# Graph attention by pairs of heads over all destinations, in place of four heads over half of them

## The chip, the cores and the metric

The kernel runs on one core of a Trainium2 chip, as one launch. The metric is the device time in microseconds (us) of that core, from launch to end; the median of a few runs is given. A profile is one execution recorded by the hardware profiler; its own time is given beside its span.

## The reference

Four graph layers, each added to a running `x` of 3125 nodes by 128 features, over the same 100000 edges. The second one, the attention, is what the change is about:

```
h = relu(layernorm(x)); h = gat(h, W1, ...); h = elu(h); h = gat(h, W2, ...); h = elu(h); x = x + h

def gat_layer(x, W, att_src, att_dst, bias, src, dst, n):      # 4 heads of 32 features, self-loops added to the edges
    h = (x @ W).reshape(n, H, C)
    a_src = jnp.einsum('nhc,hc->nh', h, att_src);  a_dst = jnp.einsum('nhc,hc->nh', h, att_dst)
    e = jax.nn.leaky_relu(a_src[src] + a_dst[dst], 0.2)
    ex = jnp.exp(e - segment_max(e, dst)[dst])
    alpha = ex / segment_sum(ex, dst)[dst]
    return segment_sum(alpha[:, :, None] * h[src], dst).reshape(n, H * C) + bias
```

## The kernel before

Nodes are padded to 25 tiles of 128 (`NT`, `NPAD` = 3200). An earlier stage counts edges into a dense matrix in device memory, `ac_dram[t][:, 1, :]`: for the 128 sources of tile `t`, how many edges go to each of the 3200 destinations. The attention runs on that matrix, so that it is dense: for a tile of sources (on the partitions), a head and a run of destinations (along the free axis), the weight of source and destination is exp of a leaky sum, times the count.

`phase` opens a stage: its buffers and semaphores, and a block in which each engine has its own instruction list. A stage begins when all engines have left the one before. Inside a stage, engines wait for each other by semaphores that are written out by hand; nothing plans the order.

`gat_layer` (called twice, once for each weight matrix) projects, finds for each source a bound `top` of the scores (the mask stage, `L1216` on), and then calls `gat_half` twice, for destinations 0 to 1599 and 1600 to 3199. I call one such call a part. A part has two stages and a tail in the second of them:

- Front stage (L1353 on): for each head, TensorE makes two rows of scores along the destinations in pieces of 400 columns (L1387 and L1389 into one bank, L1395 into another); DVE's `diag` (L1367) feeds L1389; ScalarE copies the first to `flat` (L1402), DVE makes `steep` from the second (L1375).
- Loop (L1403 on): 100 units, 25 source tiles by 4 heads. For a unit DVE computes `peak` (L1442) into one of four buffers `z`; ScalarE takes the exponential in place (L1428); DVE's `weigh` (L1461) multiplies it with the counts into one of three buffers `p`; TensorE multiplies `p` with the head's features and a block of ones (L1483), 64 output columns, heads alternately in either half of the array's columns, and sums over the source tiles in PSUM. DVE's order is `peak(i+2)`, `weigh(i)`, `peak(i+3)`, `weigh(i+1)` and so on. SyncE loads the counts of a tile (L1421) into one of two buffers. Where a source tile lies among the part's destinations, DVE adds the identity to the counts (L1455), for the self-loops; a half meets 13 such tiles.
- Tail: DVE takes the reciprocal of the sums (L1465, twice), multiplies (L1469, four times on 32 partitions), adds the bias (L1470) and applies elu (L1471 to L1474, the exponential on ScalarE, L1430).

The buffers `z` and `p` lie in `m.h`, `m.acc` and `m.acc2`, which the attention does not need otherwise; `m.x` holds the running `x` all the while. `add_to_x` (L1487) adds the result at the end, on DVE.

Of the kernel before, what the change touches and what calls it, by code (L numbers as in the profile page):

```python
# [12 lines left out]
P = 128  # L13
# [1125 lines left out]
HALF = NPAD // 2  # L1139
PIECE = HALF // 4  # L1140
# [3 lines left out]
def gat_layer(nc, m, weight, att_src, att_dst, bias, first):  # L1144
# [3 lines left out]
    with phase(nc) as (sb0, ps0, sem0, block0):  # L1148
# [192 lines left out]
        for part in range(2):  # L1341
            gat_half(nc, m, part, hw, a_src, b_col, top, att_rep, hwT)


def gat_half(nc, m, part, hw, a_src, b_col, top, att_rep, hwT):

    first = part * HALF
    pieces = [slice(k * PIECE, (k + 1) * PIECE) for k in range(4)]
    acc, acc2, h = (r.rearrange("p t f -> p (t f)") for r in (m.acc[:, :, :], m.acc2[:, :, :], m.h[:, :, :]))
    tiles = range(first // P, -(-(first + HALF) // P))  # L1350
    with phase(nc) as (sb0, ps0, sem0, block0):
        steep, flat = sb0("steep", [P, HEADS, HALF]), sb0("flat", [P, HEADS, HALF])
        with phase(nc) as (sb, ps, sem, block_):  # L1353
            minus = sb("minus", [P, P])
            diag = sb("diag", [P, 2, len(tiles), P])
            psum = ps("rows", [P, 8, 512])
            ready, spread, lowered, lain, raised = sem("ready"), sem("spread"), sem("lowered"), sem("lain"), sem("raised")
            block = block_()

            @block.vector  # L1360
            def _(dve):
                v = nc.vector
                v.memset(minus[:, :], -1.0)

                def turn(k):

                    v.tensor_tensor(diag[:, k % 2, :, :], mid(m.ident[:, :], len(tiles)), bc(top[:, tiles[0]:tiles[-1] + 1, k], P), ALU.mult).then_inc(ready, 1)  # L1367

                turn(0)
                turn(1)  # L1370
                for k in range(HEADS):
                    for n, piece in enumerate(pieces):
                        dve.wait_ge(lain, 4 * k + n + 1)
                        dve.wait_ge(spread, 4 * k + n + 1)
                        v.scalar_tensor_tensor(steep[:, k, piece], psum[:, 4 + n, 0:PIECE], 0.8, flat[:, k, piece], ALU.mult, ALU.add).then_inc(raised, 1)  # L1375
                    if k + 2 < HEADS:
                        turn(k + 2)

            @block.tensor
            def _(pe):  # L1380
                for k in range(HEADS):
                    pe.wait_ge(ready, k + 1)
                    for n, piece in enumerate(pieces):
                        if k:
                            pe.wait_ge(lain, 4 * (k - 1) + n + 1)
                        along = hwT[:, first + piece.start:first + piece.stop]
                        nc.tensor.matmul(psum[:, n, 0:PIECE], att_rep[:, 2, k, :], along, start=True, stop=False)  # L1387
                        from0 = first - tiles[0] * P + piece.start
                        nc.tensor.matmul(psum[:, n, 0:PIECE], minus[:, :], diag[:, k % 2, :, :].rearrange("p t d -> p (t d)")[:, from0:from0 + PIECE],  # L1389
                                         start=False, stop=True).then_inc(lowered, 1)  # L1390
                    for n, piece in enumerate(pieces):
                        if k:
                            pe.wait_ge(raised, 4 * (k - 1) + n + 1)
                        along = hwT[:, first + piece.start:first + piece.stop]
                        nc.tensor.matmul(psum[:, 4 + n, 0:PIECE], att_rep[:, 1, k, :], along, start=True, stop=True).then_inc(spread, 1)  # L1395

            @block.scalar
            def _(act):
                for k in range(HEADS):
                    for n, piece in enumerate(pieces):  # L1400
                        act.wait_ge(lowered, 4 * k + n + 1)
                        nc.scalar.activation(flat[:, k, piece], psum[:, n, 0:PIECE], ACT.Copy).then_inc(lain, 1)  # L1402
        with phase(nc) as (sb, ps, sem, block_):  # L1403
            count = sb("count", [P, 2, HALF])
            z = [h[:, 0:HALF], h[:, HALF:], acc[:, 0:HALF], acc[:, HALF:2 * HALF]]
            p = [acc2[:, 0:HALF], acc2[:, HALF:2 * HALF], sb("p", [P, HALF])[:, :]]
            share = [z[1 + g].rearrange("p (b n) -> p b n", n=PIECE) for g in range(2)]
            psum = ps("sums", [P, 8, 512])
            peaked, exped, owned, weighed, used, d_, floored, ended = (
                sem(n) for n in ("peaked", "exped", "owned", "weighed", "used", "d", "floored", "ended"))  # L1410
            count_in = [sem(f"count_in{k}") for k in range(2)]
            block = block_()
            units = NT * HEADS
            low = m.hT[:, first:first + HALF]

            @block.sync
            def _(sp):
                for t in range(NT):
                    if t >= 2:
                        sp.wait_ge(weighed, HEADS * (t - 1))  # L1420
                    sp.dma_start(count[:, t % 2, :], m.ac_dram[t][:, 1, first:first + HALF]).then_inc(count_in[t % 2], 16)  # L1421

            @block.scalar
            def _(act):
                for i in range(units):
                    t, k = i // HEADS, i % HEADS
                    act.wait_ge(peaked, i + 1)
                    nc.scalar.activation(z[i % 4], z[i % 4], ACT.Exp, bias=a_src[:, 1, t, k:k + 1]).then_inc(exped, 1)  # L1428
                act.wait_ge(floored, 1)
                nc.scalar.activation(z[0], z[0], ACT.Exp).then_inc(ended, 1)  # L1430

            @block.vector
            def _(dve):
                v = nc.vector
                owns = 0

                def peak(i):

                    t, k = i // HEADS, i % HEADS
                    if i >= 4:  # L1440
                        dve.wait_ge(weighed, i - 3)
                    v.scalar_tensor_tensor(z[i % 4], steep[:, k, :], a_src[:, 0, t, k:k + 1], flat[:, k, :], ALU.add, ALU.max).then_inc(peaked, 1)  # L1442
# [3 lines left out]
                for i in range(units):  # L1446
                    t = i // HEADS
                    if i + 2 < units:
                        peak(i + 2)
                    if i % HEADS == 0:  # L1450
                        dve.wait_ge(count_in[t % 2], 16 * (t // 2 + 1))
                        a, b = max(t * P, first), min((t + 1) * P, first + HALF)
                        if a < b:
                            own = count[:, t % 2, a - first:b - first]
                            v.tensor_tensor(own, own, m.ident[:, a - t * P:b - t * P], ALU.add).then_inc(owned, 1)  # L1455
                            owns += 1
                            dve.wait_ge(owned, owns)
                    dve.wait_ge(exped, i + 1)
                    if i >= 3:
                        dve.wait_ge(used, i - 2)  # L1460
                    v.scalar_tensor_tensor(p[i % 3], z[i % 4], FLOOR, count[:, t % 2, :], ALU.min, ALU.mult).then_inc(weighed, 1)  # L1461
                step = Chain(dve, d_)
                dve.wait_ge(used, units)
                for g in range(2):
                    step(v.reciprocal(share[g], psum[:, 4 * g:4 * g + 4, 0:PIECE]))  # L1465
                for k in range(HEADS):
                    base, g = k % 2 * 2 * HC, k // 2
                    sums = psum[base:base + HC, 4 * g:4 * g + 4, 0:PIECE]
                    step(v.tensor_tensor(low[k * HC:(k + 1) * HC, :].rearrange("p (b n) -> p b n", n=PIECE), sums, share[g][base + HC:base + 2 * HC, :, :], ALU.mult))  # L1469
                step(v.tensor_scalar(low, low, b_col[:, 0:1], None, ALU.add))  # L1470
                v.tensor_scalar(z[0], low, 0.0, None, ALU.min).then_inc(floored, 1)  # L1471
                dve.wait_ge(ended, 1)
                step(v.tensor_scalar(z[0], z[0], -1.0, None, ALU.add))
                step(v.scalar_tensor_tensor(low, low, 0.0, z[0], ALU.max, ALU.add))  # L1474

            @block.tensor
            def _(pe):
                for i in range(units):
                    t, k = i // HEADS, i % HEADS
                    base, bank = k % 2 * 2 * HC, k // 2 * 4  # L1480
                    pe.wait_ge(weighed, i + 1)
                    for q, piece in enumerate(pieces):
                        last = nc.tensor.matmul(psum[base:base + 2 * HC, bank + q, 0:PIECE], hw[:, t, k, :], p[i % 3][:, piece], start=t == 0, stop=t == NT - 1)  # L1483
# [3 lines left out]
def add_to_x(nc, m, src):  # L1487
    with phase(nc) as (sb, ps, sem, block_):
        block = block_()

        @block.vector
        def _(dve):
            nc.vector.tensor_tensor(m.x[:, :, :], m.x[:, :, :], src, ALU.add)
# [196 lines left out]
def gnn_kernel(nc, a, out_dram, stop=99):  # L1690
    m = Memory()
    with ExitStack() as ctx:
# [21 lines left out]
        m.mask_dram = dram("mask_dram", [NT, P, NPAD], BF16)  # L1714
        m.tile_dram = dram("tile_dram", [NPP], I32)
# [22 lines left out]
        if stop > 1:  # L1738
            with ExitStack() as middle:
# [4 lines left out]
                flip_nodes(nc, m, m.h, m.hT)  # L1744
# [46 lines left out]
```

## Time and profile before

| what | value |
|---|---|
| median of 3 runs | 8532.89 us (8525.0 to 8533.31) |
| profiled execution | 8571.14 us, span 8569.7 us |
| mean granted TensorE clock, share of full speed | 0.843 |
| busy over the span: TensorE, DVE, ScalarE, GpSimd | 5286.6, 4775.8, 1578.3, 2610.6 us |
| the attention, from the first stage of layer 1 to `x` | about 4018 to 6581 us of the span |

Times in the rows are microseconds from the span's start unless marked ns. PE is TensorE's matmuls, PEld its weight loads, DVE VectorE, ACT ScalarE, POOL GpSimd, SPq SyncE's DMA issues; L1461 is line 1461 of the kernel. A matmul of fp32 shows as two records.

### The profile page before, as it was taken

What the parts mean: (1) busy time and instruction counts of PE and PEld (TensorE: products, weight loads), DVE (VectorE), ACT (ScalarE), POOL (GpSimd) and SP (SyncE); (2) the same over time, 40 slices, a digit from 0 to 9 for tenths busy, and PEclk for the clock granted to TensorE, in tenths of its full rate; (3) what the DMA queues carried; (4) which work ended last, traced back from release to release, by engine and by line L of the source; (5) the groups of instructions that cost most, each with busy time, mean ns of one, the idle gap of its engine ahead of it and who ended that gap; (6) DMA issues with size and microseconds to landing.
All of it is one profiled execution on the core that took longest, in us unless ns stands there. A gap on an engine that the chain in (4) does not pass through costs nothing. (4 is left out here: it accounts for less than half of the span.)

```text
span 8569.7 us, 72483 instructions
## 1 busy us (share of the span) xinstructions
PE 5286.6 (62%) x19576; PEld 3506.1 (41%) x19576; DVE 4775.8 (56%) x6768; ACT 1578.3 (18%) x2964; POOL 2610.6 (30%) x2433
## 2 busy tenths in 40 slices
PE   3301112776986777776987776878685996344445
PEld 1100001555975555555872222852222443233333
DVE  6301112998455666676989898989897002111112
ACT  0000001443012222201224343014343003000000
POOL 0477775000037776670000000000000000666663
PEclk9999999999998988898559998569898998555555
DMA  2000000000233333310531111631111774111111
GB/s 62 6 2 2 2 2 3 7 7 21 77 102 104 111 116 103 108 43 22 163 108 61 35 62 43 186 109 58 39 58 46 280 265 138 43 43 42 43 43 34
DMA packets 412979, 599.17 MB, mean 70 GB/s; under 512 B 85413, under 2 KB 307011, under 8 KB 402955
## 3 DMA queue, kind: packets, MB, share of 16 engines
q1 hardware_dynamic: 334882, 487.35, 17.6%
q0 software_dynamic: 77808, 107.93, 5.1%
q8 instruction: 185, 3.03, 0.1%
q14 instruction: 104, 0.85, 0.0%
HBM read 454.24 MB, written 140.87 MB: 69 GB/s over the span
## 5 line engine op out<-in xcount | busy, mean ns | idle before, releaser
L1014 POOL DMA_INDIRECT ring<-rel_dram,rel_col x782 | 742.6, 950 | 3890.5 <-SPq L71 3417.4
L786 POOL DMA_INDIRECT cells_dram<-rec,place x816 | 864.4, 1059 | 458.1 <-issue 254.5
L1048 PE MATMUL total<-ring,onehot 128*128 x1612 | 570.3, 496 | 681.3 <-issue 671.5
L933 PE MATMUL total<-to,from 128*128 128x256 f32 x2816 | 797.7, 434 | 270.2 <-issue 237.2
L1483 PE MATMUL sums<-acc,hw 128*64 128x400 f32 x2144 | 783.9, 513 | 206.0 <-DVE acc L1461 206.0
L838 POOL DMA_INDIRECT ring<-l_dram,src_pair x600 | 734.1, 1224 | 301.1 <-issue 174.6
L542 PE MATMUL node<-moved,onehot 128*128 128x75 f32 x1584 | 374.4, 415 | 666.8 <-issue 485.0
L1025 DVE TENSOR_SCALAR onehot<-iota,loc_pair 128x128 f32<-128x128 f32 x806 | 180.0, 302 | 1068.7 <-PE total L1048 739.5
L933 PEld LDWEIGHTS total<-to,from 128*128 128x128 f32 x2816 | 575.1, 215 | 457.0 <-issue 374.5
L1048 PEld LDWEIGHTS total<-ring,onehot 128*128 128x128 f32 x1612 | 402.5, 310 | 849.6 <-issue 806.7
L542 PEld LDWEIGHTS node<-moved,onehot 128*128 128x128 f32 x1584 | 354.2, 327 | 699.4 <-issue 494.0
L838 POOL DMA_INDIRECT acc<-l_dram,src_pair x216 | 256.5, 1188 | 1129.6 <-POOLq L71 1047.2
L1483 PEld LDWEIGHTS sums<-acc,hw 128*64 128x64 f32 x2144 | 275.0, 138 | 711.1 <-DVE acc L1461 386.5
L505 ACT ACTIVATE same<-alike,unit 128x128 bf16<-128x128 f32 x800 | 282.3, 377 | 909.2 <-DVE below L407 642.3
L1483 PE MATMUL sums<-p,hw 128*64 128x400 f32 x1056 | 382.9, 505 | 83.4 <-DVE p L1461 83.4
L897 DVE TENSOR_TENSOR acc<-acc,total 128x512 f32 x204 | 140.3, 688 | 500.9 <-issue 206.1
L1580 PE MATMUL total<-strip,xl 128*128 128x512 f32 (+1 forms) x1050 | 403.8, 547 | 1.6 <-ACT xl L1587 1.6
L1428 ACT ACTIVATE acc<-acc,a_src 128x1600 f32<-128x1600 f32 x200 | 326.3, 1631 | 389.7 <-DVE acc L1442 389.7
L1428 ACT ACTIVATE h<-h,a_src 128x1600 f32<-128x1600 f32 x200 | 326.3, 1631 | 381.3 <-DVE h L1442 381.3
L1442 DVE SCALAR_TENSOR_TENSOR h<-steep,a_src,flat 128x1600 f32<-128x1600 f32 x200 | 377.4, 1889 | 1.3 <-PEq L71 1.3
L1442 DVE SCALAR_TENSOR_TENSOR acc<-steep,a_src,flat 128x1600 f32<-128x1600 f32 x200 | 377.8, 1889 | 0.0
L865 ACT ACTIVATE stage<-total 128x1280 f32<-128x1280 f32 x125 | 154.8, 1238 | 1186.7 <-PE total L933 1107.2
(380 smaller groups left out, 8734.1 us busy)
## 6 DMA issues: line engine op xcount, KB each, us to landing
strip<-ac_dram SPq DMA_DIRECT2D x75, 1600.0 KB, 7.4
ac_dram<-stage SPq DMA_DIRECT2D x125, 640.0 KB
count<-ac_dram SPq DMA_DIRECT2D x100, 800.0 KB, 4.3
h<-ac_dram SPq DMA_DIRECT2D x26, 1600.0 KB, 8.2
acc<-ac_dram SPq DMA_DIRECT2D x24, 1600.0 KB, 8.0
lo_row<-lo_dram SPq DMA_DIRECT2D x102, 256.0 KB, 3.3
rel_dram<-rows SPq DMA_DIRECT2D x25, 1024.0 KB, 5.4
mask_dram<-mask SPq DMA_DIRECT2D x25, 800.0 KB, 4.4
```

Of the source, the lines that this page charges most:

```text
L505: nc.scalar.activation(same[:, b, u, :], alike[:, b, u, :], ACT.Relu, bias=unit[:, 0:1], scale=1 / (2 * BIG), accum_out=mates[:, b, u:u + 1])
L542: last = nc.tensor.matmul(psum[:, b, u, 0:3 * NT], onehot[:, b, u, :], moved[:, b, u, :], start=True, stop=True)
L786: pool.indirect_dma_start(m.cells_dram[:, :], bass.IndirectOffsetOnAxis(ap=m.place[:, j:j + 1], axis=0), m.rec[:, j, :], None, bounds_chec ...
L838: pool.indirect_dma_start(fetched_row(j), None, m.l0_dram[:, :], bass.IndirectOffsetOnAxis(ap=m.src_pair[:, j:j + 1], axis=0)).then_inc(fe ...
L933: nc.tensor.matmul(spots[:, at(spot), :].rearrange("p o n -> p (o n)"), from_[:, n % 2, u, :], to[:, n % 2, u, :, :].rearrange("p k d -> p ...
L1014: pool.indirect_dma_start(ring[:, c % SLOTS, :], None, m.rel_dram[:, :], bass.IndirectOffsetOnAxis(ap=m.rel_col[:, c:c + 1], axis=0)).then ...
L1025: last = v.tensor_scalar(onehot[:, j % U, :], m.iota[:, :], m.loc_pair[:, j:j + 1], None, ALU.is_equal)
L1048: last = nc.tensor.matmul(total[:, at(col, D)], onehot[:, j % U, :], rows, start=False, stop=False, skip_group_check=True)
L1428: nc.scalar.activation(z[i % 4], z[i % 4], ACT.Exp, bias=a_src[:, 1, t, k:k + 1]).then_inc(exped, 1)
L1442: v.scalar_tensor_tensor(z[i % 4], steep[:, k, :], a_src[:, 0, t, k:k + 1], flat[:, k, :], ALU.add, ALU.max).then_inc(peaked, 1)
L1483: last = nc.tensor.matmul(psum[base:base + 2 * HC, bank + q, 0:PIECE], hw[:, t, k, :], p[i % 3][:, piece], start=t == 0, stop=t == NT - 1)
L1580: last = nc.tensor.matmul(total[:, cols], xl[:, t, :], into[:, cols], start=t == 0, stop=t == NT - 1)
```

## The change

`gat_half` becomes `gat_pair`, called for heads 0 and 1 and then for heads 2 and 3, each time over all 3200 destinations: 50 units of 3200 columns in a part (25 tiles by 2 heads) instead of 100 of 1600. `z` has three buffers, `h`, `acc` and `x`; `p` has two. TensorE works in pieces of 512 columns, the last of 128. The count strip is 3200 wide. Bias and elu go to a stage of their own, `gat_finish`, once a layer. As `m.x` is now a work buffer, `put_x_away` stores it to device memory ahead of the attention, and `add_to_x(back=True)` loads it again before the last addition. The front stage issues, for a piece, first the matmul that `steep` needs, then the two that `flat` needs.

```diff
+        for pair in range(HEADS // 2):
+            gat_pair(nc, m, pair, hw, a_src, top, att_rep, hwT)
+        gat_finish(nc, m, b_col)
 ...
+    pieces = [slice(c, min(c + 512, NPAD)) for c in range(0, NPAD, 512)]
+    heads = (2 * pair, 2 * pair + 1)
+    wide = [... for r in (m.h[:, :, :], m.acc[:, :, :], m.x[:, :, :], m.acc2[:, :, :])]
 ... front stage: steps = (head, piece) in order
+                for g, k in enumerate(heads):
+                    v.tensor_tensor(diag[:, g, :]..., mid(m.ident[:, :], NT), bc(top[:, :, k], P), ALU.mult).then_inc(ready, 1)
+                for n, (g, k, cols) in enumerate(steps):
+                    dve.wait_ge(lain, n + 1)
+                    dve.wait_ge(spread, n + 1)
+                    v.scalar_tensor_tensor(steep[:, g, cols], psum[:, 4 + n % 4, ...], 0.8, flat[:, g, cols], ...).then_inc(raised, 1)
 ... TensorE
+                    if n >= 4:
+                        pe.wait_ge(raised, n - 3)
+                    nc.tensor.matmul(psum[:, 4 + n % 4, 0:size], att_rep[:, 1, k, :], hwT[:, cols], start=True, stop=True).then_inc(spread, 1)
+                    if n >= 4:
+                        pe.wait_ge(lain, n - 3)
+                    nc.tensor.matmul(psum[:, n % 4, 0:size], att_rep[:, 2, k, :], hwT[:, cols], start=True, stop=False)
+                    pe.wait_ge(ready, g + 1)
+                    nc.tensor.matmul(psum[:, n % 4, 0:size], minus[:, :], diag[:, g, cols], start=False, stop=True).then_inc(lowered, 1)
 ... loop
-            z = [h[:, 0:HALF], h[:, HALF:], acc[:, 0:HALF], acc[:, HALF:2 * HALF]]
-            p = [acc2[:, 0:HALF], acc2[:, HALF:2 * HALF], sb("p", [P, HALF])[:, :]]
+            count = sb("count", [P, 2, NPAD])
+            z = wide[0:3]
+            p = [wide[3], sb("p", [P, NPAD])[:, :]]
+                    if t >= 2:
+                        sp.wait_ge(weighed, 2 * (t - 1))
+                    sp.dma_start(count[:, t % 2, :], m.ac_dram[t][:, 1, :]).then_inc(count_in[t % 2], 16)
 ... DVE, peak(i)
+                    if i >= 3:
+                        dve.wait_ge(weighed, i - 2)
+                    v.scalar_tensor_tensor(z[i % 3], steep[:, g, :], a_src[:, 0, t, ...], flat[:, g, :], ALU.add, ALU.max).then_inc(peaked, 1)
 ... DVE, unit i (peak(i + 2) stands ahead of it, as before)
+                    if i % 2 == 0:
+                        dve.wait_ge(count_in[t % 2], 16 * (t // 2 + 1))
+                        own = count[:, t % 2, t * P:(t + 1) * P]
+                        v.tensor_tensor(own, own, m.ident[:, :], ALU.add).then_inc(owned, 1)
+                        dve.wait_ge(owned, t + 1)
                     dve.wait_ge(exped, i + 1)
+                    if i >= 2:
+                        dve.wait_ge(used, i - 1)
+                    v.scalar_tensor_tensor(p[i % 2], z[i % 3], FLOOR, count[:, t % 2, :], ALU.min, ALU.mult).then_inc(weighed, 1)
 ... tail
+                share = z[0]
+                step(v.reciprocal(share, psum[:, 0:NPAD]))
+                for g, k in enumerate(heads):
+                    base = g * 2 * HC
+                    step(v.tensor_tensor(m.hT[k * HC:(k + 1) * HC, :], psum[base:base + HC, 0:NPAD], share[base + HC:base + 2 * HC, :], ALU.mult))
 ... gat_finish, a stage of its own, low in m.h
+            step(v.tensor_scalar(m.hT[:, :], m.hT[:, :], b_col[:, 0:1], None, ALU.add))
+            v.tensor_scalar(low, m.hT[:, :], 0.0, None, ALU.min).then_inc(floored, 1)
+            dve.wait_ge(ended, 1)       # ScalarE: low = exp(low)
+            step(v.tensor_scalar(low, low, -1.0, None, ALU.add))
+            step(v.scalar_tensor_tensor(m.hT[:, :], m.hT[:, :], 0.0, low, ALU.max, ALU.add))
 ... put_x_away, a stage of its own behind flip_nodes, ahead of the first gat_layer
+            sp.dma_start(m.x_dram, m.x[:, :, :]).then_inc(out, 16)
+            sp.wait_ge(out, 16)
 ... add_to_x(back=True)
+                sp.dma_start(m.x[:, :, :], m.x_dram).then_inc(x_in, 16)
+                dve.wait_ge(x_in, 16)
             nc.vector.tensor_tensor(m.x[:, :, :], m.x[:, :, :], src, ALU.add)
```

## Rows read from the trace of the kernel before

**Rows 1.** Stage windows, core 0: the loop, its first 5 us, the next 8.
```profile
core 0: us, PE busy (x) PEld busy (x) DVE busy (x) ACT busy (x) POOL busy (x), PEclk, DMA share, GB/s
...
4497.00:4857.30 360.30, 289.00 (x800) 101.69 (x800) 356.88 (x213) 164.31 (x101) 0.00 (x0) 0.99 0.18 57
...
4497.00:4502.00 5.00, 0.00 (x0) 0.00 (x0) 5.00 (x3) 4.15 (x3) 0.00 (x0) 0.75 0.78 276
4502.00:4510.00 8.00, 5.46 (x12) 2.34 (x13) 7.97 (x7) 3.70 (x4) 0.00 (x0) 0.51 0.09 36
```

**Rows 2.** Instructions in order of time, DVE in the loop: start, duration (us).
```profile
4511.47 1.88 DVE L1442 SCALAR_TENSOR_TENSOR h<-steep,a_src,flat 128x1600 f32<-128x1600 f32 x1
4513.26 1.82 DVE L1461 SCALAR_TENSOR_TENSOR acc<-acc,count 128x1600 f32<-128x1600 f32 x1
4515.00 1.89 DVE L1442 SCALAR_TENSOR_TENSOR acc<-steep,a_src,flat 128x1600 f32<-128x1600 f32 x1
4516.79 0.30 DVE L1455 TENSOR_TENSOR count<-count,ident 128x128 f32<-128x128 f32 x1
4517.12 1.82 DVE L1461 SCALAR_TENSOR_TENSOR acc<-h,count 128x1600 f32<-128x1600 f32 x1
```

**Rows 3.** Groups by line in the loop: busy us, mean ns, idle before.
```profile
L1428 ACT ACTIVATE h<-h,a_src 128x1600 f32<-128x1600 f32 x50 | 81.6, 1631 | 92.0 <-DVE h L1442 92.0
...
L1461 DVE SCALAR_TENSOR_TENSOR acc<-h,count 128x1600 f32<-128x1600 f32 x34 | 62.3, 1832 | 0.3
```

**Rows 4.** In order of time, DVE at the end of the first part.
```profile
4852.46 1.86 DVE L1461 SCALAR_TENSOR_TENSOR acc<-acc,count 128x1600 f32<-128x1600 f32 x1
4857.32 10.16 DVE L1465 RECIPROCAL h<-sums 128x1600 f32<-128x1600 f32 x1 [2.99 <-PE sums L1483]
...
4877.70 3.67 DVE L1469 TENSOR_TENSOR hT<-sums,h 32x1600 f32<-32x1600 f32 x2
...
4892.26 0.17 DVE L1363 MEMSET minus<- 128x128 f32 x1 [0.61 <-PEq L71]
```

**Rows 5.** In order of time, TensorE in the loop and at its end.
```profile
4515.14 2.90 PE L1483 MATMUL sums<-acc,hw 128*64 128x400 f32 x8 [0.63 <-DVE acc L1461]
...
4855.05 0.50 PE L1483 MATMUL sums<-p,hw 128*64 128x400 f32 x1
4855.10 2.18 PE L1483 MATMUL sums<-acc,hw 128*64 128x400 f32 x6
```

**Rows 6.** In order of time, the first front stage and the loop's start.
```profile
4459.64 3.62 DVE L1367 TENSOR_TENSOR diag<-ident,top 128x1664 f32<-128x1664 f32 x2
4461.52 1.70 PE L1387 MATMUL rows<-hwT,att_rep 128*128 128x400 f32 x2 [16.06 <-DVE diag L1367]
4463.02 1.54 PE L1389 MATMUL rows<-diag,minus 128*128 128x400 f32 x2
...
4493.09 2.85 PE L1395 MATMUL rows<-hwT,att_rep 128*128 128x400 f32 x8
...
4496.95 3.68 DVE L1442 SCALAR_TENSOR_TENSOR h<-steep,a_src,flat 128x1600 f32<-128x1600 f32 x2 [0.33 <-PEq L71]
```

**Rows 7.** In order of time, instructions of 3200 columns in other stages.
```profile
3983.15 3.55 DVE L1134 SCALAR_TENSOR_TENSOR x<-h,eps,x 128x3200 f32<-128x3200 f32 x1 [2.71 <-PEq L71]
...
4009.45 1.83 DVE L976 TENSOR_SCALAR h<-h 128x3200 f32<-128x3200 f32 x1
...
8554.09 2.87 ACT L1683 ACTIVATE acc<-acc 128x3200 f32<-128x3200 f32 x1 [9.33 <-DVE acc L1676]
```

**Rows 8.** DMA issues of 1600 KB: count, KB each, median us to landing.
```profile
l_dram<-rows SPq DMA_DIRECT2D x1, 1600.0 KB, 7.5
...
h<-ac_dram SPq DMA_DIRECT2D x1, 1600.0 KB, 8.5
acc<-ac_dram SPq DMA_DIRECT2D x1, 1600.0 KB, 13.6
...
strip<-ac_dram SPq DMA_DIRECT2D x1, 1600.0 KB, 6.4
```

**Rows 9.** In order of time, the first instructions of a stage (the projection).
```profile
4017.72 0.15 DVE L1175 TENSOR_SCALAR low<-pcol 128x1 f32<-128x1 f32 x1 [6.45 <-PEq L71]
4017.79 0.35 SPq L1164 DMA_DIRECT2D w<-in_L_gnn_W  x1
```

More of the change, by code:

```diff
@@ L1136, in _ @@
             step(v.tensor_tensor(m.x[:, :, :], m.x[:, :, :], sums, ALU.add))
-HALF = NPAD // 2
-PIECE = HALF // 4
 FLOOR = 3e38
@@ L1340, in _, with gat_pair @@
                 step(v.tensor_copy(into[:, :], sums[:, 0:NT]))
[L1341 to L1350, printed above, removed]
+        for pair in range(HEADS // 2):
+            gat_pair(nc, m, pair, hw, a_src, top, att_rep, hwT)
+        gat_finish(nc, m, b_col)
+def gat_pair(nc, m, pair, hw, a_src, top, att_rep, hwT):
+    pieces = [slice(c, min(c + 512, NPAD)) for c in range(0, NPAD, 512)]
+    heads = (2 * pair, 2 * pair + 1)
+    wide = [r.rearrange("p t f -> p (t f)")[:, 0:NPAD] for r in (m.h[:, :, :], m.acc[:, :, :], m.x[:, :, :], m.acc2[:, :, :])]
     with phase(nc) as (sb0, ps0, sem0, block0):
-        steep, flat = sb0("steep", [P, HEADS, HALF]), sb0("flat", [P, HEADS, HALF])
+        steep, flat = sb0("steep", [P, 2, NPAD]), sb0("flat", [P, 2, NPAD])
         with phase(nc) as (sb, ps, sem, block_):
             minus = sb("minus", [P, P])
-            diag = sb("diag", [P, 2, len(tiles), P])
+            diag = sb("diag", [P, 2, NPAD])
             psum = ps("rows", [P, 8, 512])
@@ L1358, in gat_half @@
             block = block_()
+            steps = [(g, k, cols) for g, k in enumerate(heads) for cols in pieces]
             @block.vector
@@ L1363, in _ @@
                 v.memset(minus[:, :], -1.0)
[L1365 to L1377, printed above, removed]
+                for g, k in enumerate(heads):
+                    v.tensor_tensor(diag[:, g, :].rearrange("p (t d) -> p t d", d=P), mid(m.ident[:, :], NT), bc(top[:, :, k], P), ALU.mult).then_inc(ready, 1)
@@ L1379, in _ @@
+                for n, (g, k, cols) in enumerate(steps):
+                    dve.wait_ge(lain, n + 1)
+                    dve.wait_ge(spread, n + 1)
+                    v.scalar_tensor_tensor(steep[:, g, cols], psum[:, 4 + n % 4, 0:cols.stop - cols.start], 0.8, flat[:, g, cols], ALU.mult, ALU.add).then_inc(raised, 1)
             @block.tensor
             def _(pe):
[L1381 to L1395, printed above, removed]
@@ new lines, in _ @@
+                for n, (g, k, cols) in enumerate(steps):
+                    size = cols.stop - cols.start
+                    if n >= 4:
[6 more added lines that the diff above has]
+                    nc.tensor.matmul(psum[:, n % 4, 0:size], minus[:, :], diag[:, g, cols], start=False, stop=True).then_inc(lowered, 1)
@@ L1397, in _ @@
             @block.scalar
             def _(act):
[L1399 to L1402, printed above, removed]
+                for n, (g, k, cols) in enumerate(steps):
+                    act.wait_ge(lowered, n + 1)
+                    nc.scalar.activation(flat[:, g, cols], psum[:, n % 4, 0:cols.stop - cols.start], ACT.Copy).then_inc(lain, 1)
@@ L1403, in gat_half @@
         with phase(nc) as (sb, ps, sem, block_):
-            count = sb("count", [P, 2, HALF])
-            z = [h[:, 0:HALF], h[:, HALF:], acc[:, 0:HALF], acc[:, HALF:2 * HALF]]
-            p = [acc2[:, 0:HALF], acc2[:, HALF:2 * HALF], sb("p", [P, HALF])[:, :]]
[L1407 to L1410, printed above, removed]
+            count = sb("count", [P, 2, NPAD])
@@ L1411, in gat_half @@
+            z = wide[0:3]
+            p = [wide[3], sb("p", [P, NPAD])[:, :]]
+            psum = ps("sums", [P, 8 * 512])
+            peaked, exped, owned, weighed, used, d_ = (sem(n) for n in ("peaked", "exped", "owned", "weighed", "used", "d"))
             count_in = [sem(f"count_in{k}") for k in range(2)]
             block = block_()
-            units = NT * HEADS
-            low = m.hT[:, first:first + HALF]
+            units = NT * 2
             @block.sync
@@ L1434, in _ @@
                 v = nc.vector
-                owns = 0
                 def peak(i):
[L1439 to L1442, printed above, removed]
+                    t, g = i // 2, i % 2
+                    if i >= 3:
+                        dve.wait_ge(weighed, i - 2)
+                    v.scalar_tensor_tensor(z[i % 3], steep[:, g, :], a_src[:, 0, t, heads[g]:heads[g] + 1], flat[:, g, :], ALU.add, ALU.max).then_inc(peaked, 1)
                 peak(0)
@@ L1446, in _ @@
                 for i in range(units):
-                    t = i // HEADS
+                    t = i // 2
                     if i + 2 < units:
                         peak(i + 2)
-                    if i % HEADS == 0:
+                    if i % 2 == 0:
                         dve.wait_ge(count_in[t % 2], 16 * (t // 2 + 1))
[L1452 to L1457, printed above, removed]
+                        own = count[:, t % 2, t * P:(t + 1) * P]
+                        v.tensor_tensor(own, own, m.ident[:, :], ALU.add).then_inc(owned, 1)
+                        dve.wait_ge(owned, t + 1)
@@ L1463, in _ @@
                 dve.wait_ge(used, units)
[L1464 to L1469, printed above, removed]
@@ L1478, in _, with gat_finish @@
                 for i in range(units):
-                    t, k = i // HEADS, i % HEADS
-                    base, bank = k % 2 * 2 * HC, k // 2 * 4
+                    t, g = i // 2, i % 2
+                    base = g * 2 * HC
                     pe.wait_ge(weighed, i + 1)
-                    for q, piece in enumerate(pieces):
-                        last = nc.tensor.matmul(psum[base:base + 2 * HC, bank + q, 0:PIECE], hw[:, t, k, :], p[i % 3][:, piece], start=t == 0, stop=t == NT - 1)
+                    for cols in pieces:
+                        last = nc.tensor.matmul(psum[base:base + 2 * HC, cols], hw[:, t, heads[g], :], p[i % 2][:, cols], start=t == 0, stop=t == NT - 1)
                     last.then_inc(used, 1)
-def add_to_x(nc, m, src):
+def gat_finish(nc, m, b_col):
     with phase(nc) as (sb, ps, sem, block_):
+        low = m.h[:, :, :].rearrange("p t f -> p (t f)")
+        d_, floored, ended = sem("d"), sem("floored"), sem("ended")
         block = block_()
@@ L1492, in _, with put_x_away, add_to_x @@
         def _(dve):
+            v = nc.vector
+            step = Chain(dve, d_)
+            step(v.tensor_scalar(m.hT[:, :], m.hT[:, :], b_col[:, 0:1], None, ALU.add))
[3 more added lines that the diff above has]
+            step(v.scalar_tensor_tensor(m.hT[:, :], m.hT[:, :], 0.0, low, ALU.max, ALU.add))
+        @block.scalar
+        def _(act):
+            act.wait_ge(floored, 1)
+            nc.scalar.activation(low, low, ACT.Exp).then_inc(ended, 1)
+def put_x_away(nc, m):
+    with phase(nc) as (sb, ps, sem, block_):
+        out = sem("out")
+        block = block_()
+        @block.sync
+        def _(sp):
+            sp.dma_start(m.x_dram, m.x[:, :, :]).then_inc(out, 16)
+            sp.wait_ge(out, 16)
+def add_to_x(nc, m, src, back=False):
+    with phase(nc) as (sb, ps, sem, block_):
+        x_in = sem("x_in")
+        block = block_()
+        if back:
+            @block.sync
+            def _(sp):
+                sp.dma_start(m.x[:, :, :], m.x_dram).then_inc(x_in, 16)
+        @block.vector
+        def _(dve):
+            if back:
+                dve.wait_ge(x_in, 16)
             nc.vector.tensor_tensor(m.x[:, :, :], m.x[:, :, :], src, ALU.add)
@@ L1747, in gnn_kernel @@
                 flip_nodes(nc, m, m.hT[:, :].rearrange("p (t n) -> p t n", t=NT), m.h[:, :, :].rearrange("p t f -> p (t f)"))
-                add_to_x(nc, m, m.h[:, :, :])
+                add_to_x(nc, m, m.h[:, :, :], back=True)
         if stop > 2:
```

18 lines of the change are left out of this document (4 added, 14 removed).

## The prediction

> **What bounds the kernel now.** I read the profile page first (busy shares in 40 slices), then the stages of the attention layers (stage windows), then the instructions in order of time inside one stage. VectorE (DVE) is at 9 tenths or more through most of the attention slices, and the stretch of 360.3 us in which one part of the attention runs its 100 units has DVE busy for 356.88 us, with TensorE at 289.00 and ScalarE at 164.31 [rows 1]. So the attention's main loop is a DVE loop, and DVE's order is simple: `peak`, `weigh`, `peak`, `weigh`, with an addition on the diagonal now and then [rows 2]. The reader is to see two things in these rows. First, DVE has no idle time there, so what the change does to DVE's instructions is what it does to the loop. Second, neighbouring DVE instructions overlap when the later one has nothing to wait for: a `weigh` of 1.82 us that starts at 4513.26 is followed by a `peak` at 4515.00, 1.74 us later; from `peak` to `weigh` it is 1.79 us. Where the later one waits for the earlier, there is no overlap, and a gap besides: the diagonal addition at 4516.79 takes 0.30, and the `weigh` that waits for it starts at 4517.12, 0.03 after its end [rows 2].
>
> There are four such parts now (two layers by two halves) and four afterwards (two layers by two pairs). Each is three stages: a front stage that makes `steep` and `flat`, the loop, and a tail that divides. I cost one part, times four.
>
> **The loop.** Now: 360.37 us from the first `peak` at 4496.95 [rows 6] to the first reciprocal at 4857.32 [rows 4]. It has 100 units of 1600 columns; a unit is 1.79 + 1.74 = 3.53, thirteen additions cost 0.33 each, and 3.0 at the end is TensorE's last unit [rows 2, 4]. After: 50 units of 3200 columns. DVE's price a column is 1/0.96 ns by these rows: the same form as `peak` takes 1.88 at 1600 and 3.55 at 3200 [rows 2, 7], so 1.67 for 1600 more. Then
> - `peak` to `weigh`: 1.79 + 1.67 = 3.46.
> - `weigh` to `peak`: without a wait 1.74 + 1.67 = 3.41. But there are three `z` buffers in place of four, so `peak(i+2)` waits for `weigh(i-1)`, which is the instruction right in front of it. That is a chained pair: the mean `weigh` of 1.832 [rows 3] + 1.67 + 0.03 = 3.53. The wait costs 0.12, 47 times. Nothing but DVE's own queue stands behind it: the exponentials read `peak`s two units ahead and the matmuls wait for `weigh` anyway.
> - The diagonal: all 25 tiles are now inside each part, 25 x 0.33 = 8.3 against 13 x 0.33 = 4.3.
> - The end: 16 matmul records of 400 columns took 0.336 us each (2.18 us for six, the last one 0.50) [rows 5], a unit is 8 of them and left DVE idle for 2.99 [rows 4]. A unit of 3200 columns streams twice as long: 5.7. The other head's unit does not delay it: records of the `p` unit and of the `acc` unit start between each other (4855.05 and 4855.10) at the usual spacing [rows 5].
>
> Sum: three unchained starts 10.4, 47 x (3.53 + 3.46) = 328.5, then 3.41 + 3.41 + 3.5 for the last `weigh`s, 8.3 and 5.7: 363.2, that is +2.8 a part and **+11 for four**. The halved number of instructions saves 0.2 for every two old units, but the wait takes back 0.12 of it and the diagonal and the long last unit take the rest. Bounds: with a wait that costs nothing, -22 +11 = -11; with `weigh` at the 1.86 that the end of a part shows [rows 4], +17.
>
> The Trainium skill speaks against the term of the wait. "VectorE: DVE Perf Modes", section "The DRAIN you can't avoid", says that DVE empties its pipe after every operation and that a semaphore between two operations costs nothing extra. By it the loop would come out 22 us lower over four parts. The rows above disagree (start to start 1.74 under a duration of 1.82 without a wait, end + 0.03 with one), so I keep the 0.12 and make the rule a rival.
>
> What hides the rest: an exponential is 1.63 now [rows 3] and at most twice that after, against a unit of 7; two `p` buffers are enough, since a unit's 5.7 of TensorE lies inside the 10.5 between `weigh(i-2)` and `weigh(i)`. The count strips double to 1600 KB and are issued after the last `weigh` of the tile before the previous one; five DVE instructions (17 us) follow before the first use, and a lone strip lands in 6.4 to 8.5 [rows 8].
>
> **The front stage.** Now 37.4 us: `diag` starts at 4459.64, TensorE at 4461.52, its last matmuls end at 4495.94 and the first `peak` starts at 4496.95 [rows 6]. TensorE streams 4 heads x 1600 columns x 3 matmuls; after, 2 heads x 3200 x 3, the same. The order is new: the first two matmuls need no `diag`, so TensorE starts with the stage, 1.9 earlier, and two 512-column matmuls at the low clock (the first 400-column pairs took 1.70 and 1.54) cover most of the first, now 3.5 us long, `diag`. I take 1.75 off a part: **-7**. Bounds -8 and 0 (if TensorE then waits for `diag`).
>
> **The tail.** Now 34.94 a part, 4857.32 to 4892.26 [rows 4]. After: one reciprocal of 3200 for the two of 1600 (10.16 each), two multiplications of 3.5 for four (3.67 a pair), gaps and 0.61 of stage change: 28.0. Bias, floor, exponential and sum move to a stage of their own, once a layer, over 3200: three of 1.83, one ScalarE pass of 2.87 [rows 7], one of 3.49, gaps and another stage change, 12.7. A layer: 68.7 against 69.9; two layers **-2.4**. Bounds -4 and 0.
>
> **x out and back.** Two transfers of 1600 KB with nothing beside them: every engine stands at the end of a stage that holds only SyncE's store and its wait, and the reload is issued in the stage whose only DVE instruction waits for it. SyncE's issue starts 0.07 after DVE's first instruction in a new stage [rows 9]. The only store of this size took 7.5; a load took 6.4 to 8.5 [rows 8]. I take 7.0 for the store, whose runs are longer than those of the 7.5 one, and 6.5 for the load, the nearest row being the lone strip. Store 0.1 + 7.0 + a stage change of 0.5, load 0.1 + 6.5: **+14.2**. Bounds 12.5 and 17.5. The weight load of the first layer is queued behind the store on SyncE, but by its stage anyway.
>
> **Sum.** 11 - 7 - 2.4 + 14.2 = **+15.8 us**. That stands on the profiled execution of 8571.14 (span 8569.7); it is 38 above the median of 8532.89, and as the durations used are of DVE, TensorE and two DMAs that need not shrink with it, I add the sum to the median: 8549 us, +0.19%. A measurement of this kernel tells about 0.2%, 17 us, from no change; the forecast is no change, close under that bound. The sum's own bounds: -11 - 8 - 4 + 12.5 = -10.5 to 17 + 0 + 0 + 17.5 = +34.5.
>
> **Rivals.**
> - *The wait on DVE's own `weigh` costs nothing* (the rule above). For it: the page; against it: the rows. Then +15.8 - 22 = -6: 8527, no change.
> - *The first strips of each part come late: slower.* SyncE issues two strips of 1600 KB at once. When two such loads were issued together at the start of the mask stage, one landed in 8.5 and the other in 13.6 [rows 8]. The first use is three `peak`s after the start, 10.4 us. Against it: the first of a pair came in time. It decides from 10.4: if the two share the engines evenly, both come at about 13.8, DVE stands for 3.4 in each part, +14: 8562, slower.
> - *TensorE cools down: slower.* It now pauses 0.63 in 3.53 [rows 5], afterwards 1.3 in 7. After the front stage's last matmul it stayed at 2.4 GHz for some 3 us: the granted clock of 4497 to 4502 is a mean of 0.75, and 0.51 follows [rows 1]. If the longer pauses let it fall to 1.2 GHz, a unit takes 10.9, more than the 10.5 between a `p` buffer's uses: some 0.4 a unit and 5.3 at each end, (20 + 5) x 4 = up to +100: 8650. Against it: the same share of columns a time, and pauses under half of those 3 us.
> - That the change does not do what it says: x's store could be dropped or the loop's order could differ; the diff shows neither.
>
> **How the numbers follow.** The sum as worked out 0.66, of which 0.40 stays within 17 us and 0.26 lands above; the free wait 0.10 (no change); late strips 0.12 (slower); the clock 0.06 (slower); 0.06 for a gain that no row shows (faster). Together: faster 0.06, same 0.50, slower 0.44. Likeliest one's own range 8538 to 8563. With a tenth left out at either end, the late strips inside and the free wait partly, the range is 8528 to 8572.
>
> **What would show it.** Right: about 363 us from first `peak` to reciprocal; `peak` starting 0.03 after the end of `weigh` and 3.53 after its start; a store stage of some 8 us with all engines idle and an idle of some 7 before the last addition to x; 28 and 12.7 us of tail. Wrong: DVE idle before the diagonal addition of the first tile (late strips), a granted clock under 0.9 in the loop, or units of 6.87 (a free wait). A loop shorter than 355 us a part would make the forecast wrong on the side of faster.

## The result, and the profile after

The changed kernel takes 8550.21 us against 8525.0 us of the kernel before (medians of 20 runs each). The ratio of the runs is 1.0025, with a 95% interval of 1.0016 to 1.0035, so the change costs about 21 us (14 to 30). Forecast were +15.8 us, +0.19%, and a range of 8528 to 8572. The time lies inside the range; the bound of 0.2% lies inside the interval.

Every ratio below is to the kernel before, run beside that experiment; by this measure the changed kernel stands at 1.0025. The kernel before had medians of 8525, 8570 and 8542 us in the three sets of runs, so total times of one set are not laid beside those of another. One of the ten executions of a later experiment (the last unit weighed in place) took 15176.29 us, for a reason that the record does not show, and its ratio leaves it out.

Stages outside the attention differ by tens of microseconds from run to run: from the span's start to the first mask stage the nine traces show 4007 to 4076 us, and the profiled execution after, span 8539.8 us, is even 30 us shorter than the one before. So where the 21 us come from is read by stage. The four loops of the changed kernel agree within 0.02 us, its four front stages within 0.9:

| stage, us | before | after | forecast of the difference | measured |
|---|---|---|---|---|
| front stages, four | 150.4 | 144.2 | -7 | -6.2 |
| loops, four | 1441.5 | 1460.0 | +11 | +18.5 |
| tails, bias and elu, two layers | 139.6 | 136.2 | -2.4 | -3.4 |
| x out and back | 0.6 | 13.0 | +14.2 | +12.4 |
| sum | | | +15.8 | +21.3 |

From the end of the first flip (the stage that transposes the nodes ahead of the attention) to the addition to x, everything included, it is 2559.9 us before and 2582.3 after, +22.4.

DVE in the loop of the changed kernel, in order of time (start and duration in us), which answers to [rows 2]:

```profile
4474.02 3.49 DVE L1437 SCALAR_TENSOR_TENSOR acc<-h,count 128x3200 f32<-128x3200 f32 x1
4477.54 3.55 DVE L1421 SCALAR_TENSOR_TENSOR h<-steep,a_src,flat 128x3200 f32<-128x3200 f32 x1
4481.01 3.49 DVE L1437 SCALAR_TENSOR_TENSOR p<-acc,count 128x3200 f32<-128x3200 f32 x1
4484.53 3.55 DVE L1421 SCALAR_TENSOR_TENSOR acc<-steep,a_src,flat 128x3200 f32<-128x3200 f32 x1
4488.00 0.28 DVE L1432 TENSOR_TENSOR count<-count,ident 128x128 f32<-128x128 f32 x1
4488.32 3.49 DVE L1437 SCALAR_TENSOR_TENSOR acc<-x,count 128x3200 f32<-128x3200 f32 x1
```

L1421 is `peak`, L1437 `weigh`. A `peak` now starts 0.03 after the end of the `weigh` that it waits for (4474.02 + 3.49, then 4477.54), 3.52 behind its start; from `peak` to `weigh` it is 3.47. That is the forecast's 3.53 and 3.46. The waits of DVE over this loop are three: 0.3 us at its start and the two shown next. None stands ahead of a diagonal addition, so the strips come in time.

The end of the loop, DVE, against [rows 4]:

```profile
4813.64 3.49 DVE L1437 SCALAR_TENSOR_TENSOR acc<-h,count 128x3200 f32<-128x3200 f32 x1
4819.15 3.49 DVE L1437 SCALAR_TENSOR_TENSOR p<-acc,count 128x3200 f32<-128x3200 f32 x1 [2.01 <-PE sums L1453]
4828.31 20.16 DVE L1441 RECIPROCAL h<-sums 128x3200 f32<-128x3200 f32 x1 [5.67 <-PE sums L1453]
4848.51 7.00 DVE L1444 TENSOR_TENSOR hT<-sums,h 32x3200 f32<-32x3200 f32 x2
4856.11 0.17 DVE L1362 MEMSET minus<- 128x128 f32 x1 [0.61 <-PEq L71]
```

Here is what the forecast did not have: 2.01 us ahead of the last `weigh`, in which DVE waits for TensorE. The same rows of TensorE (start, duration, output and input, count), against [rows 5]:

```profile
4813.46 4.93 PE L1453 MATMUL sums<-p,hw 128*64 128x512 f32 x11 [1.40 <-DVE p L1437]
4817.81 0.64 PE L1453 MATMUL sums<-acc,hw 128*64 128x512 f32 x1
4818.23 0.59 PE L1453 MATMUL sums<-p,hw 128*64 128x512 f32 x1
...
4818.77 0.27 PE L1453 MATMUL sums<-p,hw 128*64 128x128 f32 x1
4819.15 4.03 PE L1453 MATMUL sums<-acc,hw 128*64 128x512 f32 x9
4822.69 0.64 PE L1453 MATMUL sums<-p,hw 128*64 128x512 f32 x1
```

Unit 47 (on `p`) runs from 4813.46 to about 4819.04, 5.6 us. The last `weigh` writes the same `p` buffer and could have started at 4817.05; it starts when unit 47 is done. And unit 48 (on `acc`; the trace leaves buffer numbers out, so that `acc` stands for acc2 too), whose data are ready at 4817.13, has its first record at 4817.81, when unit 47 has only three records left. Records of two units alternate only there, where one unit ends and the next begins; I call that a seam.

The stages that move x, SyncE's issue and the DVE instruction behind it:

```profile
3980.06 0.33 SPq L1487 DMA_DIRECT2D x_dram<-x  x1
...
6555.39 0.32 SPq L1499 DMA_DIRECT2D x<-x_dram  x1
```
```profile
3985.72 0.15 DVE L1173 TENSOR_SCALAR low<-pcol 128x1 f32<-128x1 f32 x1 [12.16 <-PEq L71]
...
6562.00 3.49 DVE L1505 TENSOR_TENSOR x<-x,h 128x3200 f32<-128x3200 f32 x1 [13.86 <-DMA x<-x_dram]
```

The store landed in 5.2 us and the load in 6.6. From the last work of the stage ahead to the first behind it is 6.0 us with the store and 7.0 with the load, 5.7 and 6.7 more than the 0.3 that the kernel before has at either place. The granted clock in the loop, from the stage window that answers to [rows 1]:

```profile
4463.00:4828.00 365.00, 278.33 (x699) 91.80 (x700) 354.79 (x125) 149.53 (x51) 0.00 (x0) 0.98 0.31 113
```

It is 0.98: TensorE did not cool down. In the front stage TensorE starts with the stage, beside DVE's first instruction:

```profile
4427.68 2.05 PE L1376 MATMUL rows<-hwT,att_rep 128*128 128x512 f32 x2 [14.04 <-PEq L71]
4427.73 0.17 DVE L1362 MEMSET minus<- 128x128 f32 x1 [0.61 <-PEq L71]
```

### The profile page after: what moved, and what is told of

Its sections match the earlier page's. It is cut to its first block and busy times, and to the rows that moved or that the text cites. A ratio compares the mean times of both kernels' runs of the same rounds, so it can differ in the third digit from the quotient of the medians.

```text
span 8539.8 us, 70812 instructions
## 1 busy us (share of the span) xinstructions
PE 5232.8 (61%) x19128; PEld 3445.7 (40%) x19128; DVE 4759.2 (56%) x6380; ACT 1518.1 (18%) x2754; POOL 2605.3 (31%) x2433
## 5 line engine op out<-in xcount | busy, mean ns | idle before, releaser
L1453 PE MATMUL sums<-acc,hw 128*64 128x512 f32 (+1 forms) x1400 | 568.3, 558 | 220.6 <-DVE acc L1437 220.6
L1453 PE MATMUL sums<-p,hw 128*64 128x512 f32 (+1 forms) x1400 | 558.3, 550 | 129.3 <-DVE p L1437 129.3
L1453 PEld LDWEIGHTS sums<-acc,hw 128*64 128x64 f32 x1400 | 185.8, 138 | 597.8 <-issue 353.7
L1453 PEld LDWEIGHTS sums<-p,hw 128*64 128x64 f32 x1400 | 183.5, 137 | 499.4 <-issue 347.4
L562 PE MATMUL node<-seg_max,turned 128*128 128x25 f32 x1632 | 348.6, 388 | 36.0 <-DVE turned L486 36.0
L562 PEld LDWEIGHTS node<-seg_max,turned 128*128 128x128 f32 x1632 | 348.3, 333 | 36.4 <-DVE turned L486 36.4
L1331 DVE CUSTOM_DVE_ANT_0 acc<-row,mask 128x3200 f32<-128x3200 f32 x100 | 348.8, 3488 | 22.3 <-ACT mask L1296 10.4
```

The lines of the kernel that those rows point to most:

```text
L562: last = nc.tensor.matmul(psum[:, n % 2, u, 0:NT], turned[:, n % 2, u * P:(u + 1) * P], m.seg_max[:, :], start=True, stop=True)
L1331: v.tensor_tensor_reduce(dump[k % 2], row[:, k, :], mask[T % 2][:, :], 1.0, -BIG, ALU.add, ALU.max, top[:, T, k:k + 1]).then_inc(topped, 1)
L1453: last = nc.tensor.matmul(psum[base:base + 2 * HC, cols], hw[:, t, heads[g], :], p[i % 2][:, cols], start=t == 0, stop=t == NT - 1)
```

## The experiments

The theory is that the change's price is a sum of DVE's start-to-start times, waits at the seams, and two bare transfers. The first experiment tests the term on which the forecast and the Trainium skill differ, in the kernel before: one `z` buffer less, nothing else.

```diff
-            z = [h[:, 0:HALF], h[:, HALF:], acc[:, 0:HALF], acc[:, HALF:2 * HALF]]
+            z = [h[:, 0:HALF], h[:, HALF:], acc[:, 0:HALF]]
 ...
-                    if i >= 4: dve.wait_ge(weighed, i - 3)
+                    if i >= 3: dve.wait_ge(weighed, i - 2)      # z[i % 3] from here on
```

> The kernel before the change with three z buffers in place of four, and nothing else: each peak from the fourth on then waits for the weigh right in front of it. Theory A (a wait on the instruction in front costs the lost overlap and 0.03 us, some 0.11 us each, as the start times of the two traces say): the loop of a part goes from 360.4 to about 371 us (97 waits), the total is 43 us longer. Theory B (the Trainium skill, VectorE: DVE Perf Modes, section The DRAIN you can't avoid: a semaphore between two DVE operations costs nothing extra): 360.4 us a part, the total unchanged.

Measured: 372.39 us a part for 360.36, all four alike, 12.0 us for 97 waits or 0.124 each; the ratio is 1.0059 (1.0040 to 1.0077), some 50 us, of which the four loops are 48. DVE's rows, to lay beside [rows 2]:

```profile
4598.27 1.82 DVE L1461 SCALAR_TENSOR_TENSOR acc<-h,count 128x1600 f32<-128x1600 f32 x1
4600.12 1.89 DVE L1442 SCALAR_TENSOR_TENSOR h<-steep,a_src,flat 128x1600 f32<-128x1600 f32 x1
```

From `weigh` to `peak` it is 1.85 in place of 1.74, and the `peak` starts 0.03 after the end of the `weigh`. The wait on the instruction in front is not free, and theory B falls.

Next, the idle time ahead of the last `weigh`: the last unit is weighed in place, so that it needs no `p` buffer.

```diff
+            def p_of(i): return p[i % 2] if i < units - 1 else z[i % 3]
 ...
-                    if i >= 2: dve.wait_ge(used, i - 1)
+                    if 2 <= i < units - 1: dve.wait_ge(used, i - 1)
-                    v.scalar_tensor_tensor(p[i % 2], z[i % 3], FLOOR, ...
+                    v.scalar_tensor_tensor(p_of(i), z[i % 3], FLOOR, ...   # and TensorE reads p_of(i)
```

> The changed kernel, but the last unit of a part is weighed in place in its z buffer, so that it needs no p buffer. Theory A (the 2.0 us that DVE stands ahead of the last weigh comes from having two p buffers in place of three, and lies on the path): the loop goes from 365.0 to 363.0 us a part, the total 8 us down. Rival (TensorE's last unit ends when it ends, since its column half is only then free): DVE's idle time moves from the last weigh to the reciprocal, 365.0 stays.

Measured: 364.47 us, only 0.5 less. The ratio is 1.0002 (0.9988 to 1.0016). The stages account for 2 us of the way from 1.0025, which would be 1.0022; what else there may be is open. The end of the loop, DVE and then TensorE:

```profile
4868.91 3.48 DVE L1440 SCALAR_TENSOR_TENSOR acc<-acc,count 128x3200 f32<-128x3200 f32 x1
4879.64 20.16 DVE L1444 RECIPROCAL h<-sums 128x3200 f32<-128x3200 f32 x1 [7.24 <-PE sums L1456]
...
4865.32 4.93 PE L1456 MATMUL sums<-p,hw 128*64 128x512 f32 x11 [1.41 <-DVE p L1440]
4869.67 0.64 PE L1456 MATMUL sums<-acc,hw 128*64 128x512 f32 x1
```

The last `weigh` no longer waits, but the reciprocal waits 7.24 in place of 5.67. So of the 2.0 us the missing buffer makes 0.5; the other 1.5 only move, as the rival says. Its reason, the column half, is not needed: TensorE works its units off in order. Unit 47 starts at 4865.32, unit 48 at 4869.67, 4.35 later, and unit 49 is done at 4879.6, which is 2 x 4.35 and one unit's 5.6 behind 4865.32. Two `weigh`s without a `peak` between them come every 3.4 us, and TensorE can take one every 4.35.

Then DVE's order, with the same buffers and waits:

```diff
-                peak(0); peak(1)
+                peak(0); peak(1); peak(2)
                 for i in range(units):
-                    if i + 2 < units: peak(i + 2)
+                    if i and i % 2 == 0:
+                        for n in (i + 1, i + 2):
+                            if n < units: peak(n)
```

> The changed kernel with DVE's order peak, peak, weigh, weigh in place of peak, weigh, peak, weigh; buffers, operations and waits are the same, but now an instruction stands between each peak and the weigh whose buffer it takes, and a peak stands between the last weighs. Theory A (chained waits of 0.11 us and the idle 2.0 us at the end): the loop goes from 365.0 to about 357 us a part, the total 32 us down, below the kernel before. Theory B (the semaphore is free): only the idle time at the end goes, 363.0 us, 8 us down.

Measured: 358.5 to 359.6 us a part, 5.8 under the changed kernel, and a ratio of 0.9999 (0.9985 to 1.0013). Theory A's 357 is missed by 2, theory B's 363 by 4. The 2 us lie at the end again, and this time it is the clock. TensorE now gets two units at once and then nothing (the stage window, then TensorE and DVE at the last units):

```profile
4531.00:4890.00 359.00, 278.81 (x698) 91.57 (x699) 350.69 (x125) 149.42 (x51) 0.00 (x0) 0.88 0.31 114
```
```profile
4868.76 7.71 PE L1455 MATMUL sums<-acc,hw 128*64 128x512 f32 x11 [4.12 <-DVE acc L1439]
4875.88 0.64 PE L1455 MATMUL sums<-p,hw 128*64 128x512 f32 x1
...
4877.24 3.49 DVE L1439 SCALAR_TENSOR_TENSOR acc<-h,count 128x3200 f32<-128x3200 f32 x1 [1.48 <-PE sums L1455]
4881.57 3.49 DVE L1439 SCALAR_TENSOR_TENSOR p<-acc,count 128x3200 f32<-128x3200 f32 x1 [0.83 <-PE sums L1455]
```

After a pause of 4.12 eleven records take 7.71 us that took 4.93 in the changed kernel, and the mean granted clock of the loop is 0.88 in place of 0.98. This is the rival of the cooling TensorE, brought about by another order. In mid-loop it costs nothing, since DVE is the bound and waits for nothing there; at this part's end DVE stood 1.48 and 0.83 us. A unit alone takes 5.58 us in the changed kernel. At that pace unit 46, started at 4868.76, is done at 4874.34, and unit 47, 4.35 later, at 4878.69. The last two `weigh`s could have started at 4875.76 and 4879.17 and would have waited for neither.

Then the transfers of x, behind other work: the store goes out while the mask stage of the first layer runs, and the load comes in during the second layer's bias and elu.

```diff
-                put_x_away(nc, m)
 ...
+                    if first and T == 8: sp.dma_start(m.x_dram, m.x[:, :, :]).then_inc(x_out, 16)   # mask stage; waited for at its end
 ...
+            sp.dma_start(m.x[:, :, :], m.x_dram).then_inc(x_in, 16)   # gat_finish of layer 2
+            sp.wait_ge(x_in, 16)
```

> The changed kernel, but x is stored while the mask stage of the first layer runs, and loaded again while the second layer's bias and elu run. Theory A (the two transfers cost what the engines stand for them: 5.7 and 6.7 us): both stages' waits go, the total is 12.4 us down, and the mask stage stays at 419 us. Rival (the store delays the mask stage's own loads and stores, which DVE waits for there): the mask stage grows by up to 5 us and the total is 7 us down.

Measured: the store's stage is gone (5.7 us), the stretch from `gat_finish` to the addition to x is 18.72 us in place of 25.90, and the mask stage stays at 419.23. That is 12.9 us less, of which 0.5 is the scatter of the flip in between. DVE no longer waits for a DMA ahead of the addition:

```profile
6576.62 3.49 DVE L1514 TENSOR_TENSOR x<-x,h 128x3200 f32<-128x3200 f32 x1 [6.68 <-PEq L71]
```

The ratio, 1.0011 (0.9997 to 1.0024), fits 1.0025 less 12.9 us, which is 1.0010, but its interval also holds the rival's 7 us; the stages decide, and theory A holds.

The front stage, with the old wait ahead of all three matmuls of a piece:

```diff
+                    pe.wait_ge(ready, g + 1)
                     if n >= 4: pe.wait_ge(raised, n - 3)
                     nc.tensor.matmul(psum[:, 4 + n % 4, 0:size], att_rep[:, 1, k, :], ...
 ...
-                    pe.wait_ge(ready, g + 1)
```

> The changed kernel, but in the front stage TensorE waits for diag ahead of all three matmuls of a piece, as the kernel before did. Theory A (the front stage is TensorE's 32 us of streaming, and became 1.7 us shorter only because TensorE starts with the stage): the stage goes from 36.0 to about 39.5 us, since diag is 3.5 us now. Rival (the stage is shorter because of fewer, wider instructions): it stays at 36 to 37 us.

Measured, in its one profiled execution: 38.9 to 40.4 us, 39.8 in the mean, in place of 36.0; theory A holds. TensorE's first record, 3.57 us behind DVE's first instruction at 4444.10:

```profile
4447.67 2.08 PE L1377 MATMUL rows<-hwT,att_rep 128*128 128x512 f32 x2 [17.66 <-DVE diag L1364]
```

Two versions put the findings together. One keeps the order `peak`, `weigh` and moves the diagonal addition between a `weigh` and the `peak` that waits for it; x goes behind other work.

```diff
+                def own(t): ...        # the wait for the counts of tile t and its diagonal addition, as they stood in unit i
                 for i in range(units):
+                    if i and i % 2 == 0: own(t)
                     if i + 2 < units: peak(i + 2)
+                    if i == 0: own(0)
                     if i % 2 == 0: dve.wait_ge(owned, t + 1)
```

> The changed kernel with its order peak, weigh, peak, weigh, but the diagonal addition of a tile moved ahead of the peak in front of its first weigh, where it stands between a weigh and the peak that waits for that weigh; x stored and loaded behind other work. Theory A: a tile loses one chained wait and the wait behind the addition, some 0.22 us, 24 times: the loop goes from 365.0 to 359.7 us with the clock at 0.98 and 2.0 us of idle time still ahead of the last weigh; with 12.4 us for x the total is 34 us under the changed kernel, ratio 0.9985. Theory B (a semaphore between two DVE operations is free): only the addition's place changes, nothing is gained in the loop, 365.0 us.

Measured: 359.38 us a part, for the 359.7 of theory A, with the clock at 0.98, and a ratio of 0.9977 (0.9967 to 0.9988), for 0.9985. DVE's rows show both gains of a tile, no wait behind the `weigh` at 4527.62 and none behind the addition:

```profile
4527.62 3.48 DVE L1447 SCALAR_TENSOR_TENSOR p<-acc,count 128x3200 f32<-128x3200 f32 x1
4531.02 0.28 DVE L1430 TENSOR_TENSOR count<-count,ident 128x128 f32<-128x128 f32 x1
4531.23 3.54 DVE L1424 SCALAR_TENSOR_TENSOR acc<-steep,a_src,flat 128x3200 f32<-128x3200 f32 x1
```

The other takes the two-and-two order, the addition between the two `peak`s, and x behind other work:

```diff
+                peak(0); peak(1); peak(2); own(0)
 ...
+                    if i and i % 2 == 0:
+                        peak(i + 1); own(t); peak(i + 2)      # as far as there are units
                     if i % 2 == 0: dve.wait_ge(owned, t + 1)
```

> The changed kernel with three edits together: DVE's order peak, peak, weigh, weigh; the diagonal addition of the next tile between the two peaks, so that nothing waits right behind it; and x stored and loaded behind other work. Theory A (costs are DVE's start-to-start times, and TensorE works its units off in the order of issue): the loop goes from 365.0 to about 356 us (the two-and-two order alone gave 359.2, less 25 additions by 0.12 us), the stages of x lose 12.4 us, the total is 48 us under the changed kernel, a ratio of about 0.997 to the kernel before. Rival (bursts of two units let TensorE's clock fall, as the mean of 0.88 in the loop showed, and its late units then hold DVE more often): the loop stays at 359 us or above, ratio 0.999.

Measured: 355.2 to 355.4 us a part with the clock at 0.88, and a ratio of 0.9947 (0.9927 to 0.9966), some 45 us under the kernel before. The end of the first part:

```profile
4818.32 20.16 DVE L1452 RECIPROCAL h<-sums 128x3200 f32<-128x3200 f32 x1 [6.62 <-PE sums L1464]
```

In three of the four parts only the reciprocal waits at the end and no `weigh` does; in the second part the last two `weigh`s wait 0.21 and 0.83, and its loop is 0.17 longer. So the rival's 359 is refuted, though the waits that it names do occur. By stages it is 49 us under the changed kernel (38.9 in the loops and 12.9 for x, less 2.4 by which the front stages are longer), which from 1.0025 gives 0.9967, the interval's upper end; why the ratio is lower than that is open, as is why the front stages are longer. This version is 0.3 to 0.7% faster than the kernel before, and so beats both kernels.

## Why the prediction was right or wrong

The sum was right in sign and 5.5 us short of the stages' 21.3: the loops came out 7.5 and the front stages 0.8 dearer than forecast, x 1.8 and the tails 1.0 cheaper. That 8550.21 us lies so near the forecast's 8549 is luck, since the sum was added to a median of 8532.89 us from three runs, and 20 runs give 8525.0. The likeliest case was no change within 0.2%; the measured +0.25% lies just past that bound, on the side that the forecast held nearly as likely.

- The step that was wrong is the loop's last term: "The other head's unit does not delay it", together with "two `p` buffers are enough, since a unit's 5.7 of TensorE lies inside the 10.5". The second holds where a `peak` stands between two `weigh`s, and not for the last two, which follow each other. The first was read from two records that start between each other [rows 5], and these are only a seam: there TensorE gains 1.2 us (5.58 to 4.35), and otherwise it takes the units in turn. At 1600 columns this did not show, since a unit's 2.90 [rows 5] is only 1.16 longer than the 1.74 between the last `weigh`s, less than a seam. The step cost 2.0 us a part, 8 in all, of which the run with the last unit in place puts 0.5 a part to the buffer and 1.5 to TensorE's order. Without these 2.0 the loop's 365.0 would be 363.0; the forecast was 363.2.
- The wait on `weigh` was worth 0.12 as forecast (0.124 by the experiment on the kernel before). The Trainium skill's sentence that a semaphore between two operations costs nothing extra ("VectorE: DVE Perf Modes", section "The DRAIN you can't avoid") does not hold for this kernel's pairs: 1.74 us without the wait became 1.85 with it. The same section also says that a next operation that is not held starts earlier, and with that these rows agree: 1.74 is less than the 1.82 that the `weigh` takes.
- x out and back was forecast 1.8 too dear, the store alone: 5.2 us for 7.0. The load's 6.6 was right. That the engines stood for the transfers and for nothing else is shown by the run that hides both.
- The front stage became shorter by 1.55 a part in place of 1.75, and for the reason given: with the wait for `diag` put back it is 3.8 longer.
- The late strips did not occur: of 100 loads the slowest took 10.5 us, and it was not the one that DVE needed first. The cooling did not occur in the changed kernel, whose pauses are 1.4 and 1.7 us; it did in the order of two and two, with pauses of up to 4.1.

## What to carry to other kernels

Before a buffer is taken away, look at which instruction will then wait for the one right in front of it on the same engine: at 1600 and at 3200 columns alike that wait cost DVE about 0.12 us, and an order in which another instruction stands between the two took it back without memory. Look at what the order does to the other engines as well: of the two orders tried, the one that hands TensorE two units at once let its clock fall, and was the faster one all the same, since DVE is the bound. Follow the loop's schedule to its last two units: buffers that are enough in the steady state may not be where the spacing changes. A transfer that a reused buffer needs costs nothing only if it is issued where engines work: here the same two transfers cost 12.4 us in stages of their own and nothing inside others.

## What the runs showed of the hardware

- Matmuls of 64 output columns in either half of the array's columns, issued as whole units one after the other, overlapped only at a seam: queued units of 5.58 us followed each other every 4.35 us (4813.46 and 4817.81, 4865.32 and 4869.67). Whether an issue order that alternates the halves would overlap more was not tried.
- A DVE addition of 128 columns that nothing waits for at once took 0.21 us of DVE's time (4531.02 to 4531.23), against 0.32 with the wait behind it (4488.00 to 4488.32).
- TensorE's mean clock was 0.98 in a loop with pauses of 1.4 and 1.7 us and 0.88 in one with pauses of up to 4.1, with TensorE busy for 278 and 279 us. The length of a pause alone does not decide it: in the first loop of the order of two and two, eleven records took 6.6 to 7.8 us behind every pause of 4.12 and 6.4 to 6.6 behind pauses of 2.43 to 2.45, but 4.9 behind pauses of 2.55 to 2.65 and of 1.25 to 1.84.
